# Weighing the values in four 64x64 tiles, one normalization over both banks, and a new order of the steps, in a shifted-window attention with a row attention behind it

## The chip, the cores and the metric

One core of a Trainium2 chip runs the whole program. The metric is device time in microseconds, from launch to end, as the median of several runs. The profiled execution is a separate run, whose span goes from its first to its last instruction.

## The reference, cut to what matters

The input x is [4, 64, 64, 64] (batch, rows, columns, channels), all in float32.

```python
x = x + window_attention(group_norm(x))     # first stage
x = x + row_attention(group_norm(x))        # second stage

# window_attention: roll by (-4, -4), windows of 8x8 = 64 tokens, 2 heads of 32 channels
sim = q @ k.T * 32 ** -0.5 + rel_pos_bias   # 64x64 for each window and head
sim = where(shift_mask, -inf, sim)
out = softmax(sim) @ v                      # "weighing the values"
out = out @ W_out + b_out                   # then rolled back

# row_attention, for each image row of 64 tokens
f, g, h = x @ Wf + bf, x @ Wg + bg, x @ Wh + bh     # 8, 8 and 64 channels
out = sigmoid(f @ g.T) @ h
```

group_norm takes mean and variance over all rows, all columns and pairs of neighbouring channels.

## The kernel before, in words

Two batches lie on the partitions together (2 x 64 channels = 128), so there are two pairs of batches, eight strips of eight rows in each pair, and 16 chunks (`CHUNKS`) of 512 tokens for each of two batches. Each engine has its own list of instructions, written out by hand, and engines meet only by semaphores that count finished steps. The order of the calls in each engine's block is therefore the order of the work.

**The first stage on TensorE** (lines 623 to 654, one iteration for each i from 0 to 13, then chunks 14 and 15 written out at lines 731 to 750). An iteration works on three chunks at once: queries and keys of chunk i+2 (`queries_keys`, line 505), transposes of the first half of the scores of chunk i (`transpose_scores`, line 561), scores of chunk i+1 (`scores`, line 528), transposes of the second half, transposes of the attention output of chunk i-1 (`transpose_o`, line 590), weighing of the first half of the values of chunk i (`weigh_values`, line 579), values of chunk i+2 (`values`, line 548), output projection of chunk i-1 (`project`, line 606), weighing of the second half. In iterations 1 and 2 a late chunk of x is transposed as well, into the bank of the attention output; in iterations 4 and 12 (`GN_X`, `GN_X1`) a small matmul sums a group's moments (line 475), also in that bank.

Queries and keys, scores, values and projection are matmuls on tiles of 64 rows and 64 columns, four of which lie in the array (call by call a different one). Transposes use the whole 128x128 array. Weighing uses tiles of 128 rows and 64 columns: the stationary operand is the transposed probabilities of two windows (128 tokens), the moving one is `v_bd`, 128 tokens by 66, in which each window's values stand in their own 33 columns (32 and a column of ones, which gives the sum of the probabilities) with zeros in the other window's columns.

Each pe.matmul in float32 leaves two load records and two matmul records in the trace, each transpose one of each.

**VectorE** (lines 1032 to 1056): bias added to the scores (line 963, two halves), maxima of rows (line 968, two halves), normalization of the output (`normalize_o`, a reciprocal at line 974 and a multiplication at line 976, for each half), the residual (line 987, three parts), statistics of finished chunks (line 992), and in iterations 0 to 2 statistics of the late chunks of x (line 913). In the iterations 3 and 11 it aggregates a group's statistics (lines 927, 930), in 4 and 12 it makes the group's variance (lines 936 to 940).

**ScalarE** (lines 844 to 857): moves out of PSUM (queries line 801, keys line 805 in two head-wise parts, values line 813 in two parts of 64 partitions, attention output line 825) and exponentials (line 820, two halves).

**GpSimd** (lines 443 to 458): normalized input of chunk i+3 (line 401), in iterations 4 and 12 the inverse root of a variance by Newton steps of one column (lines 408 to 422), the subtraction of maxima (line 438, two halves), and later the normalized input of the second stage, x1n (line 431).

**The second stage** (lines 757 to 772) has 16 chunks again: h of chunk i+1 (`project_h`, line 684), f and g of chunk i+2 (`project_fg`, line 668), the residual transposed into the output's bank (line 713), gates times h added (line 726), gate scores of chunk i+1 (line 698). VectorE adds h's bias (line 1060), spreads f (line 1000) and copies the output (line 1069). The second half of the chunks needs the moments of the second pair of batches: statistics in VectorE (lines 1076, 1084, 1092), aggregation (line 1094), matmul (line 772), variance (line 1096), root in GpSimd (line 456), x1n of chunk 8.

## Time and profile before

| | |
|---|---|
| median of 3 runs | 171.62 us (171.09 to 172.6) |
| the profiled execution's own time | 171.57 us |
| its span | 169.8 us |
| busy PE, PE's loads | 157.1 us (93%), 120.2 us (71%) |
| busy DVE, ACT, POOL | 134.5 us (79%), 113.1 us (67%), 90.6 us (53%) |
| granted TensorE clock, mean | 1.000 |

PE is TensorE's matmuls, PEld its loads of the stationary operand, which run beside matmuls, DVE is VectorE, ACT ScalarE, POOL GpSimd. L561 is line 561 of the kernel. Busy time of PE includes the way of a matmul through the array, so that matmuls overlap in it: the distance between the starts of two groups tells how long one holds the engine, the duration of a record doesn't. In a row of the timeline the first number is the start, the second the length of the merged group, x16 the number of instructions in it, and brackets tell how long the engine stood idle before and what ended that.

### The profile page before, as it was taken

How to read it: one execution, taken by the hardware profiler on the slowest of the kernel's cores; microseconds unless marked ns; L12 is line 12 of the kernel's file. 1: busy time of each engine (PE TensorE's matmuls, PEld its weight loads, DVE VectorE, ACT ScalarE, POOL GpSimd, SP SyncE). 2: the span in 40 equal slices, each digit the busy share in tenths (PEclk: the TensorE clock that was granted, in tenths of full speed). 3: DMA queues.
4: the chain of work that ended last, by engine and by line, in shares of the span. 5: the costliest groups of instructions: out<-in, count | busy, mean ns of one | idle time of the engine just before them, and what ended most of it. 6: DMA issues, size and time to landing. Idle time of an engine off the chain costs nothing.

```text
span 169.8 us, 8333 instructions
## 1 busy us (share of the span) xinstructions
PE 157.1 (93%) x3632; PEld 120.2 (71%) x3632; DVE 134.5 (79%) x306; ACT 113.1 (67%) x195; POOL 90.6 (53%) x171
## 2 busy tenths in 40 slices
PE   4877899999999999999999999999999999999990
PEld 4856686777678677777767776787668687877680
DVE  0457898999999797797779899799899877776751
ACT  2443889798778779779777867865844654646350
POOL 8999825843856964674485478557131653130000
PEclk9999999999999999999999999999999999999999
DMA  6996960000000000000000000000004344434434
GB/s 132 217 178 137 232 152 13 13 13 0 4 4 0 4 4 4 4 0 4 4 6 0 4 4 0 4 4 0 4 19 111 77 106 99 109 84 113 108 89 124
DMA packets 35765, 9.26 MB, mean 55 GB/s; under 512 B 35696, under 2 KB 35696, under 8 KB 35728
## 3 DMA queue, kind: packets, MB, share of 16 engines
q1 hardware_dynamic: 32768, 7.94, 21.6%
q10 hardware_dynamic: 2640, 0.66, 2.0%
q8 instruction: 29, 0.48, 1.2%
q0 software_dynamic: 320, 0.12, 0.4%
q14 instruction: 8, 0.07, 0.1%
HBM read 4.52 MB, written 4.19 MB: 51 GB/s over the span
## 4 chain that ended last, share of the span: by engine, by line
PE 66%; DVE 14%; SPq 5%; POOL 4%; ACT 4%; issue 3%; DMA 2%; POOLq 0%
PE s_bank L528 9%; PE pt_bank L561 8%; PE o_bank L579 8%; PE qk_bank L505 7%; SPq L297 5%; PE pt_bank L726 5%; PE o_bank L668 5%; PE pt_bank L713 4%; PE qk_bank L684 4%; PE s_bank L698 4%; PE s_bank L548 3%; PE pt_bank L606 3%; PE o_bank L590 3%; DVE scores_s L963 2%; DMA x_in<-in_x_dram 2%
## 5 line engine op out<-in xcount | busy, mean ns | idle before, releaser
L438 POOL TENSOR_TENSOR scores_s<-scores_s,row_max 128x512 f32<-128x512 f32 x32 | 32.8, 1045 | 33.9 <-DVE row_max L968 33.9
L963 DVE TENSOR_TENSOR scores_s<-s_bank,score_bias 128x512 f32<-128x512 f32 x32 | 20.7, 686 | 9.5 <-PE s_bank L528 9.3
L866 ACT ACTIVATE g_bd<-o_bank,bias_fg 32x256 f32<-32x256 f32 x30 | 14.0, 467 | 17.5 <-DVE f_bd L1000 17.1
L820 ACT ACTIVATE probs_t<-pt_bank 128x512 f32<-128x512 f32 x32 | 19.0, 596 | 7.9 <-PE pt_bank L561 7.9
L579 PEld LDWEIGHTS o_bank<-v_bd,probs_t 128*64 128x64 f32 x512 | 17.6, 137 | 8.4 <-issue 7.7
L805 ACT ACTIVATE k_bd<-qk_bank,bias_k_bd,head_mask 128x512 f32<-128x512 f32 x30 | 23.4, 784 | 0.0
L431 POOL TENSOR_SCALAR x1n<-image,rstd,shift 128x512 f32<-128x512 f32 x16 | 12.3, 772 | 19.2 <-PE qk_bank L684 19.1
L579 PE MATMUL o_bank<-v_bd,probs_t 128*64 128x66 f32 x512 | 22.1, 228 | 0.2 <-ACT o_t L825 0.2
L561 PE MATMUL pt_bank<-ident,scores_s 128*128 128x128 f32 x128 | 20.5, 285 | 0.6 <-POOL scores_s L438 0.6
L968 DVE TENSOR_REDUCE row_max<-scores_s 128x8 f32<-128x512 f32 x32 | 20.4, 676 | 0.0
L561 PEld LDWEIGHTS pt_bank<-ident,scores_s 128*128 128x128 f32 x128 | 13.6, 141 | 8.1 <-POOL scores_s L438 5.1
L401 POOL TENSOR_SCALAR xn<-image,rstd,shift 128x32 f32<-128x32 f32 (+1 forms) x39 | 18.4, 488 | 0.0
L505 PE MATMUL qk_bank<-xn,w_qkv_bd 64*64 64x256 f32 x256 | 17.5, 388 | 0.8 <-DVE xn L954 0.6
L528 PE MATMUL s_bank<-k_bd,q_t 64*64 64x128 f32 x512 | 17.6, 275 | 0.1
L801 ACT ACTIVATE q_t<-qk_bank,bias_qs 128x512 f32<-128x512 f32 x15 | 10.4, 690 | 10.5 <-PE qk_bank L505 10.5
L813 ACT ACTIVATE v_bd<-s_bank 64x512 f32<-64x512 f32 x26 | 15.6, 600 | 0.6 <-PE s_bank L548 0.3
L528 PEld LDWEIGHTS s_bank<-k_bd,q_t 64*64 64x64 f32 x512 | 13.9, 133 | 2.7 <-issue 2.6
L1069 DVE COPY y_out<-pt_bank 128x512 f32<-128x512 f32 x15 | 10.3, 690 | 6.2 <-PE pt_bank L726 6.2
L976 DVE TENSOR_TENSOR o_tok<-o_bank,rec_sum 128x256 f32<-128x256 f32 x32 | 13.6, 424 | 1.1
L987 DVE SCALAR_TENSOR_TENSOR image<-pt_bank,bias_o,image 128x256 f32<-128x256 f32 (+2 forms) x42 | 13.9, 386 | 0.3 <-PE pt_bank L606 0.3
L1060 DVE TENSOR_TENSOR h_tok<-qk_bank,bias_h 128x512 f32<-128x512 f32 x16 | 11.0, 688 | 3.4 <-PE qk_bank L684 3.4
L913 DVE BATCH_NORM_STATS2 stats<-image 128x6 f32<-128x512 f32 x15 | 9.8, 686 | 2.6 <-ACT image L785 2.6
(122 smaller groups left out, 297.1 us busy)
## 6 DMA issues: line engine op xcount, KB each, us to landing
out_dram<-y_out SPq DMA_DIRECT2D x27, 128.0 KB, 2.4
x_in<-in_x_dram SPq DMA_DIRECT2D x24, 128.0 KB, 3.3
x_in<-in_x_dram ACTq DMA_DIRECT2D x4, 128.0 KB, 4.4
x_in<-in_x_dram SPq DMA_DIRECT2D x8, 64.0 KB, 2.6
out_dram<-y_out SPq DMA_DIRECT2D x8, 64.0 KB, 1.7
out_dram<-y_out ACTq DMA_DIRECT2D x1, 128.0 KB, 2.4
rel_run<-in_L_conv_rel_pos_dram POOLq DMA_DIRECT2D x4, 28.2 KB, 5.5
bias_qkv<-in_L_conv_b_qkv_dram POOLq DMA_DIRECT2D x6, 0.2 KB, 2.6
```

The costliest lines, as they stand in the source:

```text
L401: pool.tensor_scalar(dst, src, rstd[0][:, pair:pair + 1], shift[0][:, pair:pair + 1], ALU.mult, ALU.add).then_inc(xn_ready, 1)
L438: pool.tensor_tensor(p, p, row_max[i % 2][:, half].unsqueeze(2).to_broadcast([P, NW, Q]), ALU.subtract).then_inc(s_shifted, 1)
L505: last = pe.matmul(qk_bank[half * HALF:(half + 1) * HALF, b, t * HT:(t + 1) * HT], w_qkv_bd[rows, t, rows], xn[i % 2][rows, half * HT:(hal ...
L528: last = pe.matmul(by_window[b * Q:(b + 1) * Q, half, n // 2, n % 2], q_t[i % 2][rows, b, n], k_bd[i % 2][rows, b, n], start=True, stop=True)
L561: last = pe.transpose(pt_bank[:, half, n * P:(n + 1) * P], scores_s[i % 2][:, half, 2 * n:2 * n + 2].rearrange("p w2 k -> p (w2 k)"), iden ...
L579: last = pe.matmul(by_window[t2 * Q:(t2 + 1) * Q, :, b, h], probs_t[i % 2][:, half, t2 * HEADS + h, b * Q:(b + 1) * Q], v_bd[i % V_BUFS][: ...
L805: act.activation(k_bd[i % 2][:, :, :, h], qk_bank[:, :, HT:T].rearrange("p b (w k) -> p b w k", k=Q), ACT.Identity, bias=bias_k_bd[:, h:h ...
L813: act.activation(v_bd[i % V_BUFS][half].rearrange("p b t h w d -> p b (t h) w d")[:, :, :, w2, 0:D], values[half, :, 0:HT].rearrange("p b ...
L820: act.activation(probs_t[i % 2][:, half].rearrange("p t q -> p (t q)"), pt_bank[:, half], ACT.Exp).then_inc(exp_done, 1)
L866: act.activation(g_bd[i % 2][f_rows], rows[g_rows], ACT.Identity, bias=bias_fg[g_rows, :]).then_inc(g_moved, 1)
L963: dve.tensor_tensor(scores_s[i % 2][:, half].rearrange("p (t2 w) k -> p t2 (w k)", t2=2), s_bank[:, half].rearrange("p (t2 x) -> p t2 x", ...
L968: dve.tensor_reduce(row_max[i % 2][:, half], scores_s[i % 2][:, half], AX_X, ALU.max).then_inc(max_ready, 1)
```

## The change

- The values of a chunk are kept as `v_tok`, 33 columns for each window and head and no zeros. Each weighing call works on a 64x64 tile: 64 tokens of one window, 33 moving columns. Row tile w2 writes bank w2. There are 32 calls for a chunk in place of 16, both halves in one step, with one semaphore step at its end.
- VectorE normalizes the whole chunk with one reciprocal and one multiplication over both banks, and takes both halves' maxima in one reduction. ScalarE moves a chunk's values in one instruction. GpSimd no longer clears `v_bd`; it sets the columns of ones alone.
- TensorE's order in an iteration becomes: queries and keys, scores, (late x, moments), transposes of o, both transposes of scores, values, weighing, projection. ScalarE's becomes queries, first keys, (late x), o, both exponentials, second keys, values. VectorE's becomes normalization of chunk i-1, residual of chunk i-2, both biases, maxima, (variance), statistics.
- In iterations 4 and 12 GpSimd makes the root behind the subtraction of maxima, no longer ahead of it.
- Chunk 14's first f/g projection goes ahead of its scores; the last transposes of o go ahead of h's projection. In the second stage four statistics in place of two stand in the loop, and the moments of the second pair of batches are taken two chunks later.

```diff
-        v_bd = [sb(f"v_bd{u}", [P, 2, WP, HEADS, 2, DS]) for u in range(V_BUFS)]
+
+        v_tok = [sb(f"v_tok{u}", [P, 2, WP, HEADS, DS]) for u in range(V_BUFS)]
...
+        o_banks = ps("o_banks", [P, 2, 512])
...
+        o_bank = o0_bank, o1_bank = o_banks[:, 0], o_banks[:, 1]
...
+        def ot_bank(i):
+            return o1_bank if i != CHUNKS - 2 else qk_bank[:, 1]
...
             for u in range(V_BUFS):
-                pool.memset(v_bd[u][:], 0.0).then_inc(v_cleared, 1)
+                pool.memset(v_tok[u][:].rearrange("p b t h d -> p (b t h) d")[:, :, D:DS], 1.0).then_inc(ones_set, 1)
...
                     normalize(i + 3)
+                if i > GN_X1:
+                    normalize_x1(i - GN_X1 - 1)
+                for half in range(2):
+                    shift_scores(i + 1, half)
                 if i in (GN_X, GN_X1):
                     n, p = (0, 1) if i == GN_X else (1, 0)
                     inverse_root(n, p)
                     make_shift(n, p)
-                elif i > GN_X1:
-                    normalize_x1(i - GN_X1 - 1)
-                for half in range(2):
-                    shift_scores(i + 1, half)
...
+                for half in range(2):
+                    pe.wait_ge(exp_done, 2 * i + half + 1)
                     for b in range(2):
-                        for t2 in range(2):
-                            last = pe.matmul(by_window[t2 * Q:(t2 + 1) * Q, :, b, h],
-                                             probs_t[i % 2][:, half, t2 * HEADS + h, b * Q:(b + 1) * Q],
-                                             v_bd[i % V_BUFS][:, b, 2 * half + t2, h], start=True, stop=True)
+                        for h in range(HEADS):
+                            for m in range(2):
+                                for w2 in range(2):
+                                    t2, rows = (m + w2) % 2, slice(w2 * HALF, (w2 + 1) * HALF)
+                                    at = ((b * 2 + half) * HEADS + h) * DS
+                                    last = pe.matmul(o_bank[w2][t2 * Q:(t2 + 1) * Q, at:at + DS],
+                                                     probs_t[i % 2][rows, half, t2 * HEADS + h, b * Q:(b + 1) * Q],
+                                                     v_tok[i % V_BUFS][rows, b, 2 * half + t2, h], start=True, stop=True)
                 last.then_inc(pv_done, 1)
...
                 queries_keys(i + 2)
+                scores(i + 1)
                 if 0 < i <= LATE:
-                    pe.wait_ge(o_ready, 2 * i - 1)
+                    pe.wait_ge(o_ready, i)
                     transpose_x(CHUNKS - LATE + i - 1)
+                if i in (GN_X, GN_X1):
+                    pe.wait_ge(o_ready, i)
+                    group_moments(*((0, 1) if i == GN_X else (1, 0)))
                 if i:
+                    transpose_o(i - 1)
                     transpose_scores(i, 0)
-                if i in (GN_X, GN_X1):
-                    pe.wait_ge(o_ready, 2 * i - 1)
-                    group_moments(*((0, 1) if i == GN_X else (1, 0)))
-                scores(i + 1)
                 transpose_scores(i, 1)
                 if i:
-                    transpose_o(i - 1)
-                else:
-                    pe.wait_ge(v1_moved, 4)
+                    values(i + 2)
                 if 0 < i <= LATE:
                     pe.wait_ge(xt_moved, CHUNKS - LATE + i)
                 if i in (GN_X, GN_X1):
                     pe.wait_ge(gn_step, GN_STEPS * (2 if i == GN_X else 3))
-                weigh_values(i, 0)
-                if i < CHUNKS - 3:
+                weigh_values(i)
+                if i == 0:
                     values(i + 2)
-                if i:
+                else:
                     if i == 1:
                         pe.wait_ge(params_out, PARAMS_OUT)
                     project(i - 1)
-                weigh_values(i, 1)
-                if i == CHUNKS - 3:
-                    values(i + 2)
...
             i = CHUNKS - 2
+            pe.wait_ge(params_row, PARAMS_ROW)
+            pe.wait_ge(q_moved, i + 2)
+            pe.wait_ge(k_moved, HEADS * (i + 2))
+            project_fg(0)
             scores(i + 1)
+            transpose_o(i - 1)
             transpose_scores(i, 0)
             transpose_scores(i, 1)
-            transpose_o(i - 1)
-            weigh_values(i, 0)
-            pe.wait_ge(params_row, PARAMS_ROW)
-            project_fg(0)
-            pe.wait_ge(ot_moved, i)
-            weigh_values(i, 1)
+            weigh_values(i)
             project(i - 1)
 
             i = CHUNKS - 1
             transpose_scores(i, 0)
             transpose_scores(i, 1)
             transpose_o(i - 1)
-            weigh_values(i, 0)
-            pe.wait_ge(ot_moved, i)
-            weigh_values(i, 1)
+            weigh_values(i)
             project(i - 1)
+            transpose_o(i)
             project_h(0)
-            transpose_o(i)
             project_fg(1)
+            project(i)
             gate_scores(0)
-            project(i)
             project_fg(2)
...
                 if 0 < i < CHUNKS - 2:
-                    if i == 3:
+                    if i == 5:
                         pe.wait_ge(gn_step, GN_STEPS * 4)
...
-                if i == 2:
+                if i == 4:
                     group_moments(1, 1)
...
+                values = pt_bank if i == 0 else s_bank
+                act.activation(v_tok[i % V_BUFS][:].rearrange("p b t h d -> p b (t h) d")[:, :, :, 0:D],
+                               values[:, :, 0:HT].rearrange("p b (n d) -> p b n d", d=D), ACT.Identity).then_inc(v_moved, 1)
...
                     exponentials(i, 0)
                 move_q(i + 2)
                 if i:
+                    move_k(i + 2, 0)
+                    if i <= LATE:
+                        move_x(CHUNKS - LATE + i - 1)
+                    move_o(i - 1)
                     exponentials(i, 0)
-                if 0 < i <= LATE:
-                    move_x(CHUNKS - LATE + i - 1)
-                move_k(i + 2, 0)
+                if i == 0:
+                    move_k(i + 2, 0)
                 exponentials(i, 1)
-                if i:
-                    move_o(i - 1)
                 move_k(i + 2, 1)
                 move_values(i + 2)
...
             i = CHUNKS - 2
+            move_o(i - 1)
             exponentials(i, 0)
             exponentials(i, 1)
-            move_o(i - 1)
...
+            def find_maxima(i):
+
+                dve.wait_ge(s_moved, 2 * i + 2)
+                dve.tensor_reduce(row_max[i % 2][:].rearrange("p half w -> p (half w)"),
+                                  scores_s[i % 2][:].rearrange("p half w k -> p (half w) k"), AX_X, ALU.max).then_inc(max_ready, 2)
+
+            def normalize_o(i):
+
+                dve.wait_ge(pv_done, i + 1)
+                o = o_banks[:, :, 0:NW * DS].rearrange("p w2 (n d) -> p w2 n d", d=DS)
+                rec = rec_sum[i % 2]
+                dve.reciprocal(rec[:], o[:, :, :, D]).then_inc(rec_ready, 1)
+                dve.wait_ge(rec_ready, i + 1)
+                dve.tensor_tensor(o_tok[i % 2][:].rearrange("p w2 b half h d -> p w2 (b half h) d"), o[:, :, :, 0:D],
+                                  rec[:].unsqueeze(3).to_broadcast([P, 2, NW, D]), ALU.mult).then_inc(o_ready, 1)
...
             for i in range(CHUNKS - 1):
                 if i:
-                    normalize_o(i - 1, 1)
+                    normalize_o(i - 1)
+                if i >= 2:
+                    if i == 2:
+                        dve.wait_ge(params_out, PARAMS_OUT)
+                    add_residual(i - 2)
+                add_bias(i + 1, 0)
+                if i == CHUNKS - 2:
+                    find_max(i + 1, 0)
+                add_bias(i + 1, 1)
+                if i < CHUNKS - 2:
+                    find_maxima(i + 1)
+                else:
+                    find_max(i + 1, 1)
+                if i in (GN_X, GN_X1):
+                    group_variance(*((0, 1) if i == GN_X else (1, 0)))
                 if 2 <= i < CHUNKS - 2:
                     x1_statistics(i - 2)
-                if i in (GN_X, GN_X1):
-                    group_variance(*((0, 1) if i == GN_X else (1, 0)))
...
-                if i == CHUNKS - 2:
-                    normalize_o(i, 1)
-                if i:
-                    if i == 1:
-                        dve.wait_ge(params_out, PARAMS_OUT)
-                    add_residual(i - 1)
                 for n in X_STATISTICS.get(i, ()):
                     x_statistics(n)
                 if i in (GN_X - 1, GN_X1 - 1):
@@ -1072,27 +1063,26 @@
             i = CHUNKS - 1
             dve.wait_ge(params_row, PARAMS_ROW)
             dve.wait_ge(mask_made, 1)
+            normalize_o(i - 1)
+            add_residual(i - 2)
             move_f(0)
-            x1_statistics(i - 3)
-            normalize_o(i, 0)
-            normalize_o(i, 1)
+            normalize_o(i)
             add_residual(i - 1)
             move_h(0)
             move_f(1)
             add_residual(i)
             move_f(2)
-            x1_statistics(i - 2)
             for i in range(CHUNKS):
                 if i + 1 < CHUNKS:
                     move_h(i + 1)
                 if 0 < i < CHUNKS - 2:
                     move_f(i + 2)
                 finish(i)
-                if i < 2:
-                    x1_statistics(CHUNKS - 2 + i)
-                if i == 1:
+                if i < 4:
+                    x1_statistics(CHUNKS - 4 + i)
+                if i == 3:
                     group_moments(1, 1)
-                if i == 2:
+                if i == 4:
                     group_variance(1, 1)
```

## Rows read from the trace of the kernel before

**Rows 1.** Page, part 4: the chain that ended last, by engine.

```profile
PE 66%; DVE 14%; SPq 5%; POOL 4%; ACT 4%; issue 3%; DMA 2%; POOLq 0%
```

**Rows 2.** Timeline, PE's weight loads, one iteration (start, us, engine, line, operation).

```profile
62.51 0.64 PEld L505 LDWEIGHTS qk_bank<-xn,w_qkv_bd 64*64 64x64 f32 x16
63.53 0.42 PEld L561 LDWEIGHTS pt_bank<-ident,scores_s 128*128 128x128 f32 x4 [0.39 <-POOL scores_s L438]
64.12 0.86 PEld L528 LDWEIGHTS s_bank<-k_bd,q_t 64*64 64x64 f32 x32 [0.17 <-issue]
65.15 0.42 PEld L561 LDWEIGHTS pt_bank<-ident,scores_s 128*128 128x128 f32 x4 [0.17 <-issue]
65.54 0.47 PEld L590 LDWEIGHTS o_bank<-ident,o_tok 128*128 128x128 f32 x4
66.17 0.55 PEld L579 LDWEIGHTS o_bank<-v_bd,probs_t 128*64 128x64 f32 x16 [0.17 <-issue]
66.79 0.56 PEld L548 LDWEIGHTS s_bank<-w_qkv_bd,xn 64*64 64x64 f32 x32
67.25 0.21 PEld L606 LDWEIGHTS pt_bank<-o_t,w_o 64*64 64x64 f32 x8
67.85 0.55 PEld L579 LDWEIGHTS o_bank<-v_bd,probs_t 128*64 128x64 f32 x16 [0.39 <-issue]
68.47 0.64 PEld L505 LDWEIGHTS qk_bank<-xn,w_qkv_bd 64*64 64x64 f32 x16
```

**Rows 3.** Timeline, the other engines in the same iteration.

```profile
63.33 1.42 POOL L401 TENSOR_SCALAR xn<-image,rstd,shift 128x448 f32<-128x448 f32 x3
...
65.29 1.29 DVE L963 TENSOR_TENSOR scores_s<-s_bank,score_bias 128x512 f32<-128x512 f32 x2 [0.83 <-PE s_bank L528]
...
65.85 0.60 ACT L820 ACTIVATE probs_t<-pt_bank 128x512 f32<-128x512 f32 x1 [0.33 <-PE pt_bank L561]
...
66.34 0.68 ACT L825 ACTIVATE o_t<-o_bank,bias_qkv 128x512 f32<-128x512 f32 x1
66.50 1.27 DVE L968 TENSOR_REDUCE row_max<-scores_s 128x8 f32<-128x512 f32 x2
...
67.26 2.05 POOL L438 TENSOR_TENSOR scores_s<-scores_s,row_max 128x512 f32<-128x512 f32 x2 [2.52 <-DVE row_max L968]
...
68.26 0.99 DVE L987 SCALAR_TENSOR_TENSOR image<-pt_bank,bias_o,image 128x256 f32<-128x256 f32 x3
```

**Rows 4.** Groups by line and shape, whole span (count, busy us, mean ns).

```profile
L813 ACT ACTIVATE v_bd<-s_bank 64x512 f32<-64x512 f32 x26 | 15.6, 600 | 0.6 <-PE s_bank L548 0.3
...
L992 DVE BATCH_NORM_STATS2 stats<-image 128x6 f32<-128x512 f32 x16 | 10.9, 683 | 0.0
...
L974 DVE RECIPROCAL rec_sum<-o_bank 128x8 f32<-128x8 f32 x32 | 6.3, 197 | 0.2 <-PE o_bank L579 0.2
...
L927 DVE BATCH_NORM_AGGREGATE mean_var<-stats 128x2 f32<-128x48 f32 x4 | 1.5, 368 | 0.1
```

**Rows 5.** Timeline, PE's weight loads: starts of iterations 4, 12 and of h.

```profile
49.86 0.64 PEld L505 LDWEIGHTS qk_bank<-xn,w_qkv_bd 64*64 64x64 f32 x16
...
98.27 0.64 PEld L505 LDWEIGHTS qk_bank<-xn,w_qkv_bd 64*64 64x64 f32 x16
...
122.84 0.56 PEld L684 LDWEIGHTS qk_bank<-w_h,x1n 64*64 64x64 f32 x32 [0.39 <-issue]
```

**Rows 6.** Timeline, GpSimd's root in iteration 4: first instruction, and the shift behind.

```profile
52.91 0.19 POOL L408 TENSOR_TENSOR root_var<-group_sq 128x1 f32<-128x1 f32 x1 [0.82 <-DVE group_sq L940]
...
56.48 1.04 POOL L438 TENSOR_TENSOR scores_s<-scores_s,row_max 128x512 f32<-128x512 f32 x1
```

**Rows 7.** Timeline, second stage: x1n of chunk 8, f/g of chunks 8, 10.

```profile
135.72 1.52 POOL L431 TENSOR_SCALAR x1n<-image,rstd,shift 128x512 f32<-128x512 f32 x2
...
140.36 0.65 PE L668 MATMUL o_bank<-x1n,w_fg 128*64 128x256 f32 x4
...
145.75 0.65 PE L668 MATMUL o_bank<-x1n,w_fg 128*64 128x256 f32 x4
```

79 lines of the change are left out of this document (19 added, 60 removed).

## The prediction

> **What bounds the kernel now.** First I read the chain of work that ended last. The reader should see that two thirds of it is PE and that no other engine comes near [rows 1]. Then I read the timeline of one undisturbed iteration on PE's load side, iteration 6, from 62.51 to 68.47 us [rows 2]: 5.96 us, every group issued as soon as the one ahead lets it. The distance from the start of one row to the next is what that group holds PE for: queries and keys 1.02, transposes of scores 0.59, scores 1.03, transposes of scores and of o together 1.02, first weighing 0.62, values 0.46, projection 0.60, second weighing 0.62; sum 5.96. So inside an iteration PE sets the time, and the others wait.
>
> Those distances hold a second thing. Four 128x128 transposes followed by a 64x64 group take 0.59, eight in a row take 1.02: four cost 0.44 and something costs 0.15. Values (64x64) followed by the projection (64x64) take 0.46; the weighing (128x64), with the same eight rounds of loads (0.55 and 0.56 busy), takes 0.62 when the next group has another shape [rows 2]. The 0.15 to 0.16 appears at every border where the tile's shape changes, seven times in an iteration (64 to 128, 128 to 64, 64 to 128, 128 to 128x64, to 64, to 128x64, to 64), and not at the two borders where it stays, though the groups behind those (projection, transposes of o) begin with a wait as well. The Trainium skill ("TensorEngine Tiling (Array Packing)", Key Properties) says that a change of tiling mode drains the engine; these rows agree, with 0.15 us each.
>
> **The change, in an iteration.** The new order is queries and keys, scores, transposes of o, both transposes of scores, values, both weighings, projection. All but the transposes have 64x64 tiles, so two borders are left of seven: 5 x 0.15 = 0.75 us gone. The work itself, each distance less its border: queries and keys 0.87, scores 0.88, three times four transposes 0.44, values 0.46, projection 0.45, and the weighing.
>
> The weighing is the unknown. Before, one half is 8 calls on 128x64 tiles, 16 records in 8 rounds over two tiles; now it is 16 calls on 64x64 tiles with 33 moving columns in place of 66, 32 records in 8 rounds over four tiles. No row has 33 columns. From below: a round that follows its columns halves from 0.058 to 0.029, so 16 rounds 0.47. From above: four narrow tiles do not run beside each other, and each record costs what one costs in the two-tile form, 0.466 / 16 = 0.029 us, so 64 of them 1.86. I take 16 x 0.058 = 0.93, as now: the weighing with 66 columns and the values with 64 take the same eight rounds (0.55 and 0.56 of loads), in four tiles as in two, and 128 columns (scores, 0.86) are far from doubling them [rows 2]. What these three have in common is the 64 weight columns, and those stay. Sum: 0.87 + 0.88 + 1.32 + 0.46 + 0.93 + 0.45 = 4.91, with 2 x 0.15 5.21 us against 5.96.
>
> The Trainium skill speaks against the tiling at this place: the same page (Performance Considerations, Instruction Overhead) says that a matmul with few columns lasts as long as one with about 60, and that a factor should not be taken from a dimension that is small already. By it the narrow rounds cost what the wide ones do, which is the value taken here; halved columns then bring nothing and only the borders pay.
>
> Does something else become late at 5.21? I lay each engine beside PE, with time 0 at the first load of queries and keys: scores at 0.87, transposes at 1.90, 2.34 and 2.78, values at 3.36, weighing at 3.82, projection at 4.75. DVE: both bias adds can start 1.17 after the scores' first load (64.12 to 65.29), so at 2.04, and end at 3.33 [rows 2, 3]; values need them at 3.36, so this is just in time. One maximum over 1024 elements, from two of 0.68 that start 0.60 apart: 1.2. Statistics 0.68, normalization of both banks as one operation on 512 elements out of PSUM, like a bias add (0.69), with a reciprocal of 0.2 or a little more, in place of two pairs of half the width; residual 0.99 [rows 3, 4]. With overlaps of 0.08 between neighbours the DVE sums to 4.8, so 0.4 are free. ACT: the first load of a transpose group to its evacuation is 0.70 (65.15 to 65.85) [rows 2, 3]; o_t (0.68) starts at 2.60; a ready neighbour starts 0.11 before the end (exponential 65.85, 0.60 long, o_t at 66.34), so the exponentials start at 3.17 and 3.66 and the second ends at 4.26. The second half of the weighing starts at 4.28 and needs it with some 0.05 of latency: 0.02 to 0.05 late. One value copy over 128 partitions replaces two over 64, 0.60 each [rows 4]: 0.6 of ACT gone, off the path, but it keeps the second key copy (to 4.9) ahead of the next queries and keys at 5.2. GpSimd's two shifts (2.05) end 1.3 before the transposes of the next iteration want them [rows 3]. I take 5.22: 0.74 saved in each iteration.
>
> **The change, outside the steady iterations** (queries and keys start now at 49.86 in iteration 4, at 62.51 in iteration 6 and at 98.27 in iteration 12; the second projection of h at 122.84 [rows 2, 5]).
>
> To 49.86: four iterations x 0.74 = 2.96, and 0.3 from one value copy less ahead of iteration 0. But normalization of chunk 0 now stands behind three statistics on DVE, 0.60 apart [rows 4], and the late transposes of x in iteration 1 write its bank. From the first load of the scores: 1.17, bias adds 1.32, maximum 1.13, statistics 1.8, normalization 0.93, 0.07 to PE: 6.4. PE comes for the bank after scores 0.88, transposes and two borders 0.74, exponentials some 0.2, weighing 0.93, values 0.46, queries and keys 0.87, scores 0.88 and a border: 5.1 to 5.2. So 1.2 is lost. The extra x evacuation on ACT delays the exponentials in two iterations, 0.1 each. Net 1.85 saved.
>
> 49.86 to 62.51, 12.65 us now, with the group's moments of the second half. The variance moves behind the maximum, and the weighing must wait for it (their bank is one): the DVE, pushed by the aggregation of the statistics (0.37 and a square of the mean [rows 4]) to start its bias adds at 2.40, ends the maximum at 4.93 and the variance at 5.2, where PE would weigh at 4.2. The iteration becomes 5.27 + 0.93 + 0.45 = 6.65. GpSimd's root moves behind the shifts: 3.57 (52.91 to 56.48) [rows 6] from 7.06, then normalization 1.42 [rows 3] to 12.05, 0.05 to PE, which queries and keys wait for; PE alone would come at 11.87. So 12.1: 0.55 saved in place of 1.5.
>
> 62.51 to 98.27: six iterations, 6 x 0.74 = 4.44 saved.
>
> 98.27 to 122.84, 24.57 now: 6.65 for the second such iteration, 5.22, then the two chunks without queries. The f/g projection first (0.58), scores 1.03, transposes 1.31, exponentials exposed 0.35, weighing 0.95, projection 0.45: to 16.7. Last chunk: 3.1, as its second shift comes 0.5 late; 0.7 for the normalization of the last chunk, which nothing covers now; then transposes 0.59, h 0.46, f/g 0.58, projection 0.60, gate 0.44, f/g 0.73 and the border: 24.05. 0.5 saved.
>
> After 122.84: two statistics fewer stand between the last residuals and the next bias adds, where PE waits for DVE; one of 0.68 [rows 4] was exposed: 0.6 saved. But the group's moments of the second half are taken two chunks later, and GpSimd's root of 3.57 and x1n hang on them. Now x1n of chunk 8 is there at 135.72 + 0.77 = 136.49 and the f/g projection of chunk 8 runs at 140.36: 3.87 to spare. Two chunks are 145.75 - 140.36 = 5.39 [rows 7]. So PE waits 5.39 - 3.87 = 1.5, up to 1.9 by the longer chunks in which the group lies; I take 1.7. Net 1.1 lost.
>
> Sum: 1.85 + 0.55 + 4.44 + 0.5 - 1.1 = 6.2 us. The profiled execution took 171.57 for a span of 169.8, 0.05 off the median of 171.62; 171.6 - 6.2 = **165.4 us**.
>
> **Rivals.** (1) The exponentials come late in each iteration: ACT's instructions do not overlap by the 0.1 that I count, and the second ends at 2.60 + 0.68 + 0.60 + 0.60 = 4.48 [rows 3], 0.25 late, 13 times: 3.3 us, 168.7. For: no slack is left at that wait. Against: the o_t at 66.34 starts before the exponential ahead of it has ended. (2) Narrow rounds follow their columns: the weighing costs 0.47; then the exponentials bound the iteration at 5.0, 13 x 0.22 = 2.9 more: 162.5. For: wide groups do follow columns. Against: equal rounds at 64 and 66. (3) Slower: the four narrow tiles do not overlap. 64 records at 0.029 are 1.86, 0.93 more in each of 16 chunks: 14.9, 180.3. It decides against the change from 6.2 / 16 = 0.39 us more, a weighing of 1.32 or 0.021 a record. Against: values, 64 columns in four tiles, need 0.0146 a record. The Trainium skill ("TensorE: Matmul & The Clock Gate", Part 1) names about 25 ns as the least distance of two matmuls however narrow; 64 of them would be an estimate of 1.6 us, hence about 176, but the values' records here follow each other in less. (4) The 0.15 is not the shape's but the wait's at a group's start: then the new iteration with eight groups in place of nine saves 0.15, 5.81, and the losses outside stay: 165.4 + 13 x 0.59 = 173.1. Against: two groups begin with a wait and have no gap.
>
> **How the numbers follow.** Forecast 0.60, (1) 0.14, (2) 0.10, (3) 0.07, (4) 0.05; 0.04 for the group's iterations and the wait for x1n costing some 5 us more than worked out, about 170.5, no change. One per cent (1.7 us) is about what a measurement here can tell. Faster by over 1%: 0.60 + 0.14 + 0.10 = 0.84; within, with (4): 0.05 + 0.04 = 0.09; slower, (3): 0.07. The range holds the forecast and rivals (1) and (2): 162 to 169.
>
> **What would show it.** Right: in a steady iteration two gaps of 0.15 on the load side, starts of queries and keys 5.2 apart, the weighing's 64 records in 0.93 or a little more; PE idle for the DVE's variance in two iterations, for GpSimd's x1n once in the second stage by 1.7. Wrong: the weighing at 1.3 or above; iterations at 5.5 with PE waiting for exponentials; gaps that remain where shapes are equal. No wait for x1n of chunk 8 would make the time about 163.7.

## The result, and the profile after

The changed kernel took 170.55 us in the median of four runs (168.8 to 170.56), the kernel before 172.11 beside it (171.09 to 172.65): a ratio of 0.989, 95% interval 0.984 to 0.993. It is faster by 1.1%. The forecast was 165.4 with a range of 162 to 169: the direction holds, the size does not, and the result lies outside the range. The profiled execution of the changed kernel took 170.56 us for a span of 168.8. The intervals here and below leave out disturbed executions, which the medians hold; in run 4 below these are four of six, its profiled execution among them.

The page of the changed kernel, its queue of instructions and its chain by engine, answers [rows 1]:

```profile
q8 instruction: 33, 0.54, 1.4%
...
PE 64%; DVE 19%; SPq 5%; issue 4%; POOL 2%; DMA 2%; ACT 1%; DVEq 0%; POOLq 0%
```

PE has given little of the chain away, DVE has gained 5 points and "issue" one. The first line will matter below: instructions come in 33 packets of 0.54 MB / 33 = 16 KB; the page of the kernel before has 29. These are PE's: 8288 records of its loads and matmuls in 33 packets, and 7264 in 29, are 250 to 251 a packet. The timeline of PE's weight loads answers [rows 2, 5]: a pause in iteration 2, the start and the weighing of iteration 4, the whole of iteration 7, a pause in iteration 9, then the last chunks (iteration 12 starts at 95.73).

```profile
39.14 1.05 PEld L521 LDWEIGHTS s_bank<-k_bd,q_t 64*64 64x64 f32 x31
40.92 0.13 PEld L521 LDWEIGHTS s_bank<-k_bd,q_t 64*64 64x64 f32 x1 [0.74 <-issue]
...
50.18 0.83 PEld L498 LDWEIGHTS qk_bank<-xn,w_qkv_bd 64*64 64x64 f32 x16
...
56.38 1.02 PEld L575 LDWEIGHTS o_banks<-v_tok,probs_t 64*64 64x64 f32 x64 [1.88 <-DVE group_sq L926]
...
68.11 0.83 PEld L498 LDWEIGHTS qk_bank<-xn,w_qkv_bd 64*64 64x64 f32 x16
68.97 1.05 PEld L521 LDWEIGHTS s_bank<-k_bd,q_t 64*64 64x64 f32 x32
70.20 0.42 PEld L586 LDWEIGHTS o_banks<-ident,o_tok 128*128 128x128 f32 x4 [0.17 <-issue]
70.59 0.90 PEld L551 LDWEIGHTS pt_bank<-ident,scores_s 128*128 128x128 f32 x8
71.67 0.56 PEld L538 LDWEIGHTS s_bank<-w_qkv_bd,xn 64*64 64x64 f32 x32 [0.18 <-DVE scores_s L949]
72.18 1.05 PEld L575 LDWEIGHTS o_banks<-v_tok,probs_t 64*64 64x64 f32 x64
73.11 0.24 PEld L602 LDWEIGHTS pt_bank<-o_t,w_o 64*64 64x64 f32 x8
...
83.00 0.92 PEld L575 LDWEIGHTS o_banks<-v_tok,probs_t 64*64 64x64 f32 x53
84.55 0.25 PEld L575 LDWEIGHTS o_banks<-v_tok,probs_t 64*64 64x64 f32 x10 [0.63 <-issue]
...
112.32 1.05 PEld L575 LDWEIGHTS o_banks<-v_tok,probs_t 64*64 64x64 f32 x64 [0.69 <-issue]
...
117.65 0.42 PEld L586 LDWEIGHTS o_banks<-ident,o_tok 128*128 128x128 f32 x4 [1.09 <-DVE o_tok L969]
...
121.06 0.56 PEld L675 LDWEIGHTS qk_bank<-w_h,x1n 64*64 64x64 f32 x32 [0.39 <-issue]
```

Iteration 7 is what was forecast. Its seven distances are 0.86, 1.23, 0.39, 1.08, 0.51, 0.93 and 0.28, sum 5.28 us against 5.96 before; there are two gaps of 0.17 and 0.18, both where the tile's shape changes; the weighing's 64 records in four narrow tiles hold PE for 0.93. But two other kinds of line have no counterpart before. The second part of a group of one shape stands 0.74 or 0.63 us behind the first, with "issue" as the releaser: PE waited for no semaphore. And the weighing of iteration 4 waits 1.88 us for a tiny product on DVE. Window by window, iterations 7, 9 and 10 (length, then busy time of each engine, granted clock):

```profile
68.11:73.39 5.28, 5.28 (x169) 4.73 (x165) 4.87 (x10) 4.19 (x8) 3.45 (x6) 1.00 0.03 6
...
78.66:84.95 6.29, 5.78 (x168) 4.98 (x164) 5.02 (x10) 4.51 (x8) 4.20 (x7) 1.00 0.01 3
84.95:90.39 5.44, 5.44 (x170) 5.10 (x165) 4.95 (x9) 3.96 (x7) 2.82 (x5) 1.00 0.01 3
```

The clock is full in all of them, so the extra 1.01 us of iteration 9 is not the clock's. The other engines, in the timeline: iteration 4, then 7, then the second stage; they answer [rows 3, 6, 7].

```profile
55.27 2.04 POOL L431 TENSOR_TENSOR scores_s<-scores_s,row_max 128x512 f32<-128x512 f32 x2 [2.02 <-DVE row_max L959]
55.30 1.03 DVE L926 TENSOR_TENSOR group_sq<-group_mean 128x1 f32<-128x1 f32 x1
57.28 0.19 POOL L401 TENSOR_TENSOR root_var<-group_sq 128x1 f32<-128x1 f32 x1
...
70.33 1.29 DVE L949 TENSOR_TENSOR scores_s<-s_bank,score_bias 128x512 f32<-128x512 f32 x2 [0.27 <-PE s_bank L521]
71.48 1.08 ACT L805 ACTIVATE probs_t<-pt_bank 128x512 f32<-128x512 f32 x2
71.72 1.22 DVE L959 TENSOR_REDUCE row_max<-scores_s 128x16 f32<-128x1024 f32 x1
...
138.91 2.27 POOL L424 TENSOR_SCALAR x1n<-image,rstd,shift 128x512 f32<-128x512 f32 x3
139.73 0.65 PE L658 MATMUL o_banks<-x1n,w_fg 128*64 128x256 f32 x3 [1.76 <-POOL x1n L424]
```

Both bias adds end at 71.62 and the values begin at 71.67, just in time as worked out; both exponentials end at 72.56, before the weighing's second half. The f/g projection of chunk 8 waits for x1n, 1.76 us by this line. And a product of 128x1 elements takes 1.03 us, within 0.03 us of the time of GpSimd's first shift beside it. By groups of one shape, whole span (the first two answer [rows 4]):

```profile
L799 ACT ACTIVATE v_tok<-s_bank 128x512 f32<-128x512 f32 x14 | 8.7, 618 | 1.0 <-PE s_bank L538 1.0
L967 DVE RECIPROCAL rec_sum<-o_banks 128x16 f32<-128x16 f32 x16 | 4.0, 249 | 2.8 <-PE o_banks L575 2.8
L926 DVE TENSOR_TENSOR group_sq<-group_mean 128x1 f32<-128x1 f32 x4 | 2.4, 589 | 0.0
```

A value copy over 128 partitions costs what one over 64 did (0.62 against 0.60), as assumed. The mean of 0.589 for the product is of four: two are short, two take 1.03.

Where the expected time went, stage by stage (us):

| stage | before | forecast | after | missed |
|---|---|---|---|---|
| to iteration 4 | 49.9 | 48.0 | 50.2 | 2.2 |
| iterations 4, 5 | 12.65 | 12.1 | 12.66 | 0.6 |
| iterations 6 to 11 | 35.76 | 31.32 | 32.89 | 1.6 |
| iteration 12 to the second h | 24.57 | 24.05 | 25.33 | 1.3 |
| the rest of the span | 46.9 | 48.0 | 47.7 | -0.3 |

The sum of the last column, 5.4, is the miss of 5.2 to within the rounding. Two theories came of this. A: PE ran out of instructions; the changed kernel has 64 more records of matmuls and weight loads in an iteration, and does them in less time. B: the pauses belong to the narrow tiles, the new order, or to what other engines and transfers do there. Beside both stands the late variance in iterations 4 and 12.

### The profile page after: what moved, and what is told of

Same layout as the page of the kernel before. It is cut to its first block, busy times and chain, and to the rows that moved or that the text cites. A ratio compares the mean times of both kernels' runs of the same rounds, so it can differ in the third digit from the quotient of the medians.

```text
span 168.8 us, 9283 instructions
## 1 busy us (share of the span) xinstructions
PE 148.9 (88%) x4144; PEld 124.8 (74%) x4144; DVE 131.9 (78%) x258; ACT 104.0 (62%) x180; POOL 87.8 (52%) x165
## 4 chain that ended last, share of the span: by engine, by line
PE 64%; DVE 19%; SPq 5%; issue 4%; POOL 2%; DMA 2%; ACT 1%; DVEq 0%; POOLq 0%
PE o_banks L575 8%; PE s_bank L521 7%; PE qk_bank L498 6%; PE pt_bank L551 6%; SPq L296 5%; PE pt_bank L717 5%; PE o_banks L658 5%; PE pt_bank L704 5%; DVE scores_s L949 5%; PE qk_bank L675 4%; PE o_banks L586 4%; DVE row_max L959 4%; PE s_bank L689 3%; PE pt_bank L602 3%; PE s_bank L538 3%
## 5 line engine op out<-in xcount | busy, mean ns | idle before, releaser
L852 ACT ACTIVATE g_bd<-o_banks,bias_fg 32x256 f32<-32x256 f32 x30 | 14.0, 467 | 17.5 <-DVE f_bd L993 17.1
L575 PE MATMUL o_banks<-v_tok,probs_t 64*64 64x33 f32 x1024 | 19.1, 221 | 4.7 <-DVE group_sq L926 3.5
L575 PEld LDWEIGHTS o_banks<-v_tok,probs_t 64*64 64x64 f32 x1024 | 17.4, 134 | 5.9 <-DVE group_sq L926 3.7
L789 ACT ACTIVATE q_t<-qk_bank,bias_qs 128x512 f32<-128x512 f32 x15 | 10.3, 688 | 17.8 <-PE qk_bank L498 17.8
L805 ACT ACTIVATE probs_t<-pt_bank 128x512 f32<-128x512 f32 x32 | 17.4, 596 | 2.0 <-PE pt_bank L551 1.9
L521 PEld LDWEIGHTS s_bank<-k_bd,q_t 64*64 64x64 f32 x512 | 16.1, 133 | 3.3 <-issue 2.2
L394 POOL TENSOR_SCALAR xn<-image,rstd,shift 128x32 f32<-128x32 f32 (+1 forms) x39 | 18.4, 487 | 0.1
L959 DVE TENSOR_REDUCE row_max<-scores_s 128x16 f32<-128x1024 f32 x14 | 17.1, 1220 | 1.4
L551 PE MATMUL pt_bank<-ident,scores_s 128*128 128x128 f32 x128 | 16.9, 274 | 0.0
L498 PEld LDWEIGHTS qk_bank<-xn,w_qkv_bd 64*64 64x64 f32 x256 | 11.3, 133 | 2.8 <-issue 1.0
L810 ACT ACTIVATE o_t<-o_banks,bias_qkv 128x512 f32<-128x512 f32 x15 | 10.3, 686 | 4.0 <-PE o_banks L586 3.3
L993 DVE SCALAR_TENSOR_TENSOR f_bd<-o_banks,bias_fg,batch_mask 128x512 f32<-128x512 f32 x15 | 11.2, 745 | 1.7 <-PE o_banks L658 1.7
```

What stands on the lines that cost most here:

```text
L394: pool.tensor_scalar(dst, src, rstd[0][:, pair:pair + 1], shift[0][:, pair:pair + 1], ALU.mult, ALU.add).then_inc(xn_ready, 1)
L498: last = pe.matmul(qk_bank[half * HALF:(half + 1) * HALF, b, t * HT:(t + 1) * HT], w_qkv_bd[rows, t, rows], xn[i % 2][rows, half * HT:(hal ...
L521: last = pe.matmul(by_window[b * Q:(b + 1) * Q, half, n // 2, n % 2], q_t[i % 2][rows, b, n], k_bd[i % 2][rows, b, n], start=True, stop=True)
L551: last = pe.transpose(pt_bank[:, half, n * P:(n + 1) * P], scores_s[i % 2][:, half, 2 * n:2 * n + 2].rearrange("p w2 k -> p (w2 k)"), iden ...
L575: last = pe.matmul(o_bank[w2][t2 * Q:(t2 + 1) * Q, at:at + DS], probs_t[i % 2][rows, half, t2 * HEADS + h, b * Q:(b + 1) * Q], v_tok[i % V ...
L805: act.activation(probs_t[i % 2][:, half].rearrange("p t q -> p (t q)"), pt_bank[:, half], ACT.Exp).then_inc(exp_done, 1)
```

## The experiments

| run | edit | us (runs) | against before, 95% interval |
|---|---|---|---|
| 1 | changed, empty instructions (a repeat) | 169.63 (6) | 0.983 to 0.992 |
| 2 | changed, wide tiles | 171.28 (12) | 0.991 to 0.999 |
| 3 | changed, variance ahead of the maxima | 167.63 (6) | 0.971 to 0.980 |
| 4 | changed, moments of the second stage early | 170.0 (6) | 0.969 to 0.982 |
| 5 | before, empty instructions (a repeat) | 171.76 (12) | 0.996 to 1.005 |
| 6 | changed, product with a scalar | 167.9 (6) | 0.973 to 0.984 |
| 7 | changed, group's chain early | 167.51 (6) | 0.969 to 0.978 |
| 8 | 7 and 4 together | 166.25 (6) | 0.961 to 0.971 |
| 9 | before, 96 waits more in an iteration | 292.0 (4) | 1.691 to 1.709 |
| 10 | changed, 48 waits more in an iteration | 251.45 (4) | 1.452 to 1.470 |
| 11 | changed, 128 waits at the start | 180.88 (4) | 1.049 to 1.060 |
| 12 | 8, moments behind the scores | 165.01 (6) | 0.958 to 0.967 |
| 13 | before, matmuls split in two | 175.19 (4) | 1.011 to 1.025 |
| 14 | changed, matmuls split in two | 182.11 (4) | 1.050 to 1.066 |
| 15 | before, matmuls split in four | 190.73 (4) | 1.090 to 1.115 |

**Run 2: order and tile apart.**

```diff
-                        for m in range(2):
-                            for w2 in range(2):
...
+                        for t2 in range(2):
+                            last = pe.matmul(by_window[t2 * Q:(t2 + 1) * Q, :, b, h],
+                                             probs_t[i % 2][:, half, t2 * HEADS + h, b * Q:(b + 1) * Q],
+                                             v_tok[i % V_BUFS][:, b, 2 * half + t2, h], start=True, stop=True)
```

Expected: 

> The changed kernel's order, normalization and maxima, but the weighing goes back to 128x64 tiles with 66 columns (16 calls in a chunk in place of 32). Left out: the values of the second window of each pair are not put into their own columns, so the output is not the reference's; the buffers are set to one, which takes GpSimd some 2.8 us in the head. By the prediction's step a border between tile shapes costs 0.15 us and the narrow rounds cost what the wide ones do: two borders come back, a steady iteration goes from 5.27 to 5.57 us. Theory A (pauses are missing instructions): with 1000 instructions of PE fewer the pauses of 0.7 us inside groups are gone, so iterations 7 to 11 are equal. Sum: 13 x 0.3 = 3.9 us longer less 2 to 2.5 us of pauses: about 172. If instead the tile, not the order, gave the gain, iterations are near 5.96; if the order gave all, near 5.27 and the time near 168.

Measured: every iteration from 5 to 11 lasts 5.51 or 5.52 us, where 5.57 was expected. In the timeline of PE's weight loads:

```profile
71.79 0.56 PEld L538 LDWEIGHTS s_bank<-w_qkv_bd,xn 64*64 64x64 f32 x32 [0.19 <-DVE scores_s L948]
72.42 1.01 PEld L573 LDWEIGHTS o_banks<-v_tok,probs_t 128*64 128x64 f32 x32
73.50 0.21 PEld L600 LDWEIGHTS pt_bank<-o_t,w_o 64*64 64x64 f32 x8
```

Values hold PE for 0.63 and the weighing for 1.08, in place of 0.51 and 0.93 in the narrow form: 0.12 and 0.15 for the two borders, nothing else. So of 0.69 us saved in an undisturbed iteration the order gave 0.44 and the tile 0.25, and the tile only by its borders. No iteration of this kernel from 2 on has a pause; it has 29 packets of instructions, like the kernel before.

**Runs 3 and 6: the variance.** Run 3 moves it ahead of the maxima, run 6 leaves it and changes one instruction:

```diff
-                dve.tensor_tensor(group_sq[n][:, p, 1:2], mean, mean, ALU.mult).then_inc(gn_step, 1)
+                dve.tensor_scalar(group_sq[n][:, p, 1:2], mean, mean, None, ALU.mult).then_inc(gn_step, 1)
```

Expected of run 3: 

> The changed kernel with one edit: DVE works out the group's variance right behind the two bias adds and ahead of the maxima, in both iterations that have one. Theory A: the weighing of iterations 4 and 12 waits 1.88 and 1.86 us for the variance because it stands behind the maxima, and its last product takes 1.03 us in place of 0.15 because GpSimd's shift runs beside it. Then both waits go, the product is back at 0.15, what is left is some 0.3 us of later maxima: iteration 4 goes from 7.41 to 5.6 to 6.0, 3 us saved in all, about 167.5. Theory B: something else of these iterations is late next (GpSimd's root still behind the shifts, then normalization of x two iterations on): iteration 4 shorter but 5 or 6 longer by as much, time within 1 us of 170.5.

Expected of run 6: 

> The changed kernel with one instruction in another form: the square of the group's mean is made by an operation with one tensor and one scalar per partition, in place of a product of two tensors. Same place, same order, same result. Theory A: the product of two tensors in SBUF is held up while GpSimd's subtraction of two tensors runs beside it (1.03 us, to within 0.04 us of the end of the first shift, in place of 0.15); the other form is not. Then it takes 0.1 to 0.25 us, the weighing of iterations 4 and 12 starts 0.85 us earlier, 1.7 us saved, 168.8. Theory B: any DVE operation at this place waits as long, for instance for the write of the mean behind it. Then it stays at 1.0 and the time at 170.5.

Measured in run 6, timeline of iteration 4:

```profile
54.80 2.04 POOL L431 TENSOR_TENSOR scores_s<-scores_s,row_max 128x512 f32<-128x512 f32 x2 [2.02 <-DVE row_max L959]
54.83 0.21 DVE L926 TENSOR_SCALAR group_sq<-group_mean 128x1 f32<-128x1 f32 x1
55.09 1.02 PEld L575 LDWEIGHTS o_banks<-v_tok,probs_t 64*64 64x64 f32 x64 [1.06 <-DVE group_sq L926]
```

The same place, the same shift beside it, 0.21 us in place of 1.03; the wait of the weighing falls from 1.88 to 1.06, iterations 4 and 12 from 7.41 and 7.39 to 6.59. Theory A of run 6 is shown: it was the form with two tensors. Iteration 5 gave 0.44 of the gain back (5.69 in place of 5.25), as PE waited for xn there. The Trainium skill ("SBUF — State Buffer", SBUF: two separate sides) says that a DVE operation with two SBUF inputs and a GpSimd operation that reads SBUF share one pair of ports under an exclusive lock, so that the later one stands still for the whole of the earlier; these rows agree, with 0.88 us for a product of 128x1. But not every such operation of GpSimd holds the product up. In run 12 below it runs beside the normalization of x, which reads one tensor and takes its factors one per partition (timeline from 51.6 to 51.9 us; its second instruction lasts from 51.67 to 52.03):

```profile
51.68 0.18 DVE L926 TENSOR_TENSOR group_sq<-group_mean 128x1 f32<-128x1 f32 x1
51.32 0.71 POOL L394 TENSOR_SCALAR xn<-image,rstd,shift 128x32 f32<-128x32 f32 x2
```

It ended at 51.86, not at 52.03. Here only GpSimd's operation on two tensors did the harm, and the measurement decides.

Run 3: iterations 4 and 12 fall to 5.50, and the product is back at 0.15. Both theories hold in part: iteration 5 became 6.82, with 0.71 us of a pause and this wait (timeline, start of iteration 6):

```profile
61.65 0.64 PEld L498 LDWEIGHTS qk_bank<-xn,w_qkv_bd 64*64 64x64 f32 x16 [1.04 <-POOL xn L394]
```

That is the root behind the shifts, which the prediction had placed there. In the changed kernel iteration 4 was so late itself that it hid this.

**Run 4: the moments of the second stage.** The statistics of the last four chunks, the moments and their waits go back two chunks:

```diff
-                if i < 4:
-                    x1_statistics(CHUNKS - 4 + i)
-                if i == 3:
+                if i < 2:
+                    x1_statistics(CHUNKS - 2 + i)
+                if i == 1:
```

Expected: 

> The changed kernel with the statistics of the last four chunks and the group's moments of the second stage back at their old places (two chunks earlier). Theory A, the prediction's step: the f/g projection of chunk 8 waits 1.98 us for x1n because the moments come two chunks later; the old places remove that wait and bring back two statistics of 0.68 us, of which one stood on the path: 1.3 us less, about 169.2. Theory B: PE waits for something else at the same place or later in the second stage (the output's copies, the f/g evacuations), so the wait moves and the time stays within 0.5 us of 170.5.

Measured: the f/g projection of chunk 8 starts without a wait. From the second h to the end of the span run 4 takes 47.6 us, of which 1.36 are two pauses (0.54 ahead of 146.43 and 0.82 ahead of 158.88), so 46.2 without them, and the changed kernel, which has no such pause there, 47.7: 1.5 saved, 1.3 expected. Run 8 gives the same by the median: 166.25 against the 167.51 of run 7, 1.26.

**Runs 1 and 5: repeats.** Empty instructions were to shift the program (run 1) and to raise the number of instructions (run 5).

Expected of run 1: 

> The changed kernel with 128 empty instructions at the start of PE's program, ahead of its first wait, where PE has nothing to do yet. Theory A: the pauses inside groups that wait for no semaphore (40.16 us, 0.76; 83.81 us, 0.73; the long scores at 79.5) are PE waiting for its own instructions, which come in pieces of 16 KB. Then each pause is tied to a place in the program where a piece ends, and with the program shifted by about half a piece (some 2 us of a steady iteration) the pauses lie at other instructions, inside other groups, or vanish; the sum of them may change by up to 2 us, time 168.5 to 171. Theory B: the pauses hang on what the other engines or the transfers of data do at that moment. Then iterations 2 and 9 stay the long ones (6.62 and 6.29 us between starts of queries and keys) with the pause at the same instruction, and the time stays at 170.5.

Expected of run 5: 

> The kernel before, with nothing of the change, but with two empty instructions of PE behind every call of queries and keys, scores, values and weighing: 112 more in an iteration, so that PE works through about as many instructions in a us as in the changed kernel (some 64). Theory A: PE runs out of instructions; the pauses of 0.4 to 0.9 us inside groups come with the number of instructions alone. Then the kernel before, whose iterations are all 5.96 to 6.4, gets such pauses, each ending some 1.3 us behind the end of a transfer of the queue that brings instructions, as in every run so far; 2 to 5 of them, 1 to 4 us. Theory B: the pauses come from the narrow tiles or the new order. Then iterations stay equal, at 5.96 or longer by a fixed amount that the empty instructions cost themselves.

They test nothing of this: the empty instructions are not in the program that the chip ran, and the queue brings 33 and 29 packets as without them. As repeats they still tell two things. The kernel before has equal iterations in both executions (5.96 from 6 to 11, to 0.01). The changed kernel does not repeat: iterations 2 and 9, 6.62 and 6.29 us in its first profile, are 5.78 and 5.28 in run 1, and the pause in iteration 0, 0.28 in the first profile, is 0.82.

**Runs 9, 10, 11: more instructions by waits.** PE waits again for a semaphore that is long set.

Expected of run 9: 

> The kernel before, with nothing of the change, but with PE waiting again, four times behind every call of scores, values and weighing, for a semaphore that was set at the start. Unlike empty instructions these stay in the program: 96 more instructions in an iteration, so that PE takes some 61 a us. What one costs PE itself no trace shows. Theory A (PE runs out of instructions): the transfers of the instruction queue rise from 29 to 35, and the iterations, all 5.96 to 6.4 before, get pauses of 0.3 to 1 us in single groups, at different places in each iteration, each ending 1.2 to 1.5 us behind the end of such a transfer. Theory B (the narrow tiles or the new order make the pauses): the iterations stay equal among themselves, at 5.96 or longer by what the waits cost.

Expected of run 10: 

> The changed kernel with two more waits for a semaphore long set behind every call of scores and weighing, 48 more instructions of PE in an iteration (some 72 a us). Theory A: more pauses than the two to four of the changed kernel's loop, in most iterations, at shifting places; if instructions come at a bounded rate, the iterations have a floor of that rate, 6 us or so. Theory B: the same two or three pauses as before, at the same instructions, with all iterations longer by one amount.

Expected of run 11: 

> The changed kernel with 128 instructions more at the start of PE's program, waits for a semaphore that is set at once, where PE has nothing to do yet. Empty instructions in the first run of this kind were not in the program that the chip ran, so that run was a repeat of the changed kernel; these are. Theory A: the pause inside the scores of iteration 2 (0.5 to 1.0 us in seven of eight executions with this program ahead of it) moves to another group, as the pieces in which instructions come now end at other places of the program. Theory B: it stays in the scores of iteration 2. The time is 168.5 to 171 by either.

Runs 9 and 10 missed. The edits write twice as many waits (192 and 96 in an iteration, 256 in run 11), and the trace has one record for two of them: 1536, 768 and 128 more than without. Such a record costs PE 0.08 to 0.1 us: iterations of 13.55 us for 96 of them (7.6 us more, with the granted clock at 0.75 in such an iteration), 10.3 for 48 (5.0 more, at 0.83), so that a part of both is the clock's, and in run 11 the first queries and keys start at 28.38 in place of 18.4 to 18.8, some 10 us for 128. PE was slowed far below the rate in question. Run 11 keeps the loop as it is. Its iteration 2 has no pause (5.76), but iteration 1 has one in the weighing (0.33) and iteration 7 one in the scores (0.55). By itself that doesn't tell a shift from chance, since run 1 has other iterations long as well; counted in instructions, behind run 15, it does.

**Runs 13, 14, 15: more instructions by smaller matmuls.** Wide calls are cut by columns, same tiles, weights and order, for instance:

```diff
-                        for b in range(2):
+                        for c in (0, P):
+                            for b in range(2):
...
-                            last = pe.matmul(qk_bank[half * HALF:(half + 1) * HALF, b, t * HT:(t + 1) * HT],
+                                last = pe.matmul(qk_bank[half * HALF:(half + 1) * HALF, b, t * HT + c:t * HT + c + P],
```

Expected of run 13: 

> The kernel before, with nothing of the change, but every call of queries and keys, scores and projection is split into two with half the columns: the same columns, weights and tile shapes, 112 more records of matmuls and weight loads in an iteration. 64 columns in four tiles follow their columns as the values do, so the split itself should cost little: scores 64 records at 0.0146 are 0.93 in place of 0.88. PE then takes about 380 instructions in 6.0 us, 63 a us, as the changed kernel does. Theory A (PE runs out of instructions): the transfers of the instruction queue rise from 29 to 36, and two or more of iterations 2 to 11 get a pause of 0.3 to 1 us in one group, each ending 1.2 to 1.6 us behind the end of such a transfer; in the two executions of the kernel before there is none in these iterations. Theory B (narrow tiles or the new order make the pauses): all iterations of one kind stay equal, 6.0 to 6.1.

Expected of run 14: 

> The changed kernel with the same split: 112 more records of PE in an iteration, some 440 instructions in 5.4 us, 82 a us. Theory A: nearly every iteration gets a pause, and the mean iteration is well above the 5.27 of the undisturbed one by more than the 0.1 that the split costs, for instance 6 us. Theory B: iterations of 5.3 to 5.4 with the same two or three pauses as without the split.

Expected of run 15: 

> The kernel before with a finer split: queries and keys and the projection in four, the scores in two; 208 more records of matmuls and weight loads in an iteration, 472 in all, with the same columns, tiles and order. In the run with the coarser split the iterations took 6.18 us with 376 records, 61 a us, without a pause; the changed kernel takes 328 in 5.27 us, 62 a us, with a few; with the split it took 440 in 6.49 us, 68 a us, with a pause in every iteration. Theory A (records come to PE at no more than some 68 a us): 472 records in 6.2 to 6.3 us would be 75 a us, so most iterations of the kernel before get a pause now and their mean is 6.9 us; pauses end 1.2 to 1.6 us behind the end of a transfer of the instruction queue. Theory B (narrow tiles or the new order are needed): iterations of 6.2 to 6.4, all equal.

Run 13 missed theory A's number: 36 packets, but the iterations from 6 to 11 last 6.18 us each, with no pause; there are three elsewhere. Run 14 hit: a pause in every iteration. Three of its windows (records of matmuls and of loads stand in brackets):

```profile
72.58:79.55 6.97, 5.75 (x230) 5.28 (x224) 4.96 (x10) 4.25 (x8) 3.50 (x6) 1.00 0.02 5
79.55:86.46 6.91, 5.93 (x231) 5.45 (x225) 4.98 (x10) 4.21 (x8) 3.81 (x7) 1.00 0.01 2
...
92.64:98.92 6.28, 5.92 (x230) 5.34 (x223) 4.92 (x10) 4.28 (x8) 3.05 (x5) 1.00 0.02 5
```

PE stands idle for 0.4 to 1.2 us in each, at full clock (the 230 and 224 records of the first are the iteration's 220 of each kind and a few of its neighbours'). Run 15 decides. It is the kernel before, with wide tiles and the old order, and its windows from 6 to 11 are:

```profile
72.26:79.58 7.32, 7.23 (x241) 6.42 (x237) 5.12 (x13) 4.76 (x8) 3.08 (x6) 1.00 0.02 4
79.58:87.09 7.51, 7.23 (x240) 6.42 (x236) 5.12 (x13) 4.75 (x9) 3.42 (x6) 1.00 0.02 4
87.09:93.94 6.85, 6.85 (x240) 6.17 (x236) 5.12 (x13) 4.76 (x9) 3.43 (x6) 1.00 0.02 5
...
100.79:107.64 6.85, 6.85 (x240) 6.17 (x236) 5.12 (x13) 4.76 (x9) 3.44 (x6) 1.00 0.02 5
107.64:114.95 7.31, 7.12 (x241) 6.30 (x237) 5.12 (x13) 4.77 (x9) 3.44 (x6) 1.00 0.02 4
```

Three equal iterations of 6.85 show what the split itself costs (more than the 6.2 to 6.3 that I expected); the other three are 0.5 to 0.7 longer. In the second of them the pause stands inside the scores, in the timeline:

```profile
81.66 1.01 PEld L530 LDWEIGHTS s_bank<-k_bd,q_t 64*64 64x64 f32 x57 [0.17 <-issue]
83.09 0.31 PEld L530 LDWEIGHTS s_bank<-k_bd,q_t 64*64 64x64 f32 x7 [0.42 <-issue]
```

So neither the narrow tiles nor the new order is needed: more instructions alone bring the pauses to a kernel that had none in these iterations. By records, 376 in 6.18 us (61 a us, run 13) bring none; 328 in 5.27 (62, the changed kernel) a few; 472 in 6.85 (69, run 15) one in half of the iterations; 440 in some 5.5 (80, run 14, an iteration less its pauses) one in each, which makes them 6.49 in the mean. There is no sharp limit in this rate.

That the pause is the wait for an instruction is read from the transfers. In the window from 81.7 to 83.3 us of the changed kernel, ahead of its pause in iteration 9, the list of DMA queues has one line:

```profile
q8 instruction: 1, 0.02, 5.4%
```

5.4% of 16 engines for 1.6 us is one packet of 1.4 us; it starts at 81.8 and ends at 83.2, and PE goes on at 84.55, 1.36 behind its end. In the fifteen profiled executions without runs 9 and 10 there are 56 gaps of a quarter of a us or more between PE's loads inside a group, from 17 us on, that no semaphore explains; each one ends 1.2 to 1.6 us behind the end of such a packet, though these come at least 3.3 us apart.

The places of the pauses say the same. In iteration 2 of run 3 the pause splits the scores as it did in the changed kernel, behind 31 of 32 loads (timeline):

```profile
40.08 0.13 PEld L521 LDWEIGHTS s_bank<-k_bd,q_t 64*64 64x64 f32 x1 [0.73 <-issue]
```

Count PE's records of loads and matmuls from the start of its program. In the changed kernel and the seven runs that leave this number as it is (1, 3, 4, 6, 7, 8, 12), 27 of the 56 gaps stand behind only seven records, 726, 1250, 3866, 4912, 7534, 8056 and 8318, which lie whole multiples of 262 apart, to 3 records. In run 11 they stand behind 1374, 3208 and 6874, 262 or a multiple apart again, but this row of places is shifted by 137 against the other, about half a packet for 128 instructions more: theory A of run 11. So pauses stand where one packet ends and the next begins, and theory B, by which other engines or transfers make them, is out. Whether such a place shows a pause hangs on how far the packet is ahead: from iteration 6 to 11 PE comes to a place 3.8 to 5.5 us behind the end of a packet in the kernel before, 2.0 to 3.3 in run 13, 1.4 to 2.6 in the changed kernel and 1.3 to 1.5 in run 14, where each is a pause or close to one. Why one packet comes later than another of the same program stays open.

The Trainium skill ("Runtime: NRT & Kernel Launch", Instruction fetch mechanics) has the packets as well, blocks of 16 KiB with 256 instructions that the sequencer fetches ahead, and says that crossing a block's border is mostly hidden, since instructions are issued more slowly than they arrive. Of the kernel before the loop agrees; in the changed one it isn't hidden, at 0.3 to 0.7 us a gap in the first profile and up to 1.0 in run 8, and the measurement decides.

**Runs 7, 8, 12: the group's chain.** DVE's variance stands ahead of the bias adds and GpSimd's root ahead of the shifts in all three; in run 7 PE takes the moments ahead of the scores, in run 12 behind them; runs 8 and 12 have the early moments of run 4.

```diff
+                if i in (GN_X, GN_X1):
+                    group_variance(*((0, 1) if i == GN_X else (1, 0)))
                 add_bias(i + 1, 0)
```

Expected of run 7: 

> The changed kernel with the group's chain earlier: PE takes the moments between queries and keys and the scores, DVE the variance ahead of the bias adds, GpSimd the root ahead of the shifts. Theory: the variance left out of the path removes 1.9 us twice, as in the run with the variance ahead of the maxima (5.49 in place of 7.41), and the root, some 3.6 us from 2.0 behind the iteration's start, ends before the next normalization of x, so the wait of 1.04 us for xn in the next iteration goes as well. Against it: two more changes of tile shape (0.3), bias adds and maxima 0.35 later. Iterations 4 and 5 together 10.9 to 11.4 (12.66 in the changed kernel, 12.10 with the variance alone), in all 167.0. Rival: the shifts behind the root come too late (root to 5.6, shifts to 7.7, PE wants the first at 7.2 or so) and iteration 5 gets 0.5 longer for each: 168.

Expected of run 8: 

> The kernel of the run before this one, with the statistics and the moments of the second stage two chunks earlier as well. If the two parts add up, the wait for x1n of chunk 8 (1.95 us) goes at the price of one statistic of 0.6 to 0.7: 1.2 less than the run before, about 165.8. If the second stage then waits elsewhere, no less than 0.5 below it.

Expected of run 12: 

> The changed kernel with the moments of the second stage early, the variance ahead of the bias adds and the root ahead of the shifts, but PE takes the group's moments behind the scores, where it did. In the run with the moments ahead of the scores PE waited 0.81 us for the normalization of o that stood behind the aggregation on DVE, and changed the tile's shape twice more. Theory: that wait is covered by the scores here, the variance is there when the bias adds can start, so iterations 4 and 12 are 5.5 to 5.7 in place of 6.18 and 6.5 to 6.8: 1.2 to 1.8 saved against the kernel with both parts, about 164.8. Rival: the root, now from 2.5 to 6.1 behind the iteration's start, makes the shifts so late that iteration 5 waits for them: no gain, 166.

Run 7: iterations 4 and 5 are 6.18 and 5.27, 11.45 together (10.9 to 11.4 expected), in all 167.51; the wait for xn is gone. Run 8: 166.25, 165.8 expected. Run 12: 165.01, 164.8 expected; iteration 4 is 5.82, and 12 is 6.67 with a pause of 0.68 in it. Iteration 4 in the timeline:

```profile
51.05 0.30 PEld L468 LDWEIGHTS o_banks<-mean_var,pair_avg 128*128 128x128 f32 x2 [0.17 <-issue]
51.19 0.51 PEld L586 LDWEIGHTS o_banks<-ident,o_tok 128*128 128x128 f32 x4
51.66 0.90 PEld L551 LDWEIGHTS pt_bank<-ident,scores_s 128*128 128x128 f32 x8
53.11 0.56 PEld L538 LDWEIGHTS s_bank<-w_qkv_bd,xn 64*64 64x64 f32 x32 [0.55 <-DVE scores_s L949]
53.57 1.05 PEld L575 LDWEIGHTS o_banks<-v_tok,probs_t 64*64 64x64 f32 x64
```

The weighing waits no more; what is left is 0.55 at the values, for bias adds that stand behind the variance. The rival fell: the root ran from 51.99 to 55.6, the shifts until 57.6, and iteration 5 still takes 5.27. This version beats both kernels: 0.962 of the kernel before, where the changed one has 0.989, some 4.6 us less (5.5 by the medians, which were not taken side by side).

## Why the prediction was right and wrong

Right, with their sizes: 0.15 us for each change of tile shape (0.12 and 0.15 when two come back); narrow rounds cost what wide ones do (0.93 forecast, 0.93 measured); bias adds just in time, exponentials not late; the iteration at 5.28 against 5.22; the wait for x1n at 1.8 to 2.0 against 1.7, and its removal worth 1.5. Rivals 1 to 4 all fell: no exponential was late in a steady iteration, the rounds did not shrink, the tiles overlap, the borders pay. The last case, 0.04 for some 5 us more in the group's iterations and at x1n, has the time but not the place: there it was 1.5.

Wrong, the first and largest: the step that takes the saving of one undisturbed iteration and gives it to each of them. It rests on PE being able to work without end at the rate of the new iteration, since in [rows 2] every group follows the one ahead; but those rows are at 264 records in 5.96 us, 44 a us, and the change asks for 62. Lost to pauses in the profiled execution: 0.75 in iteration 2, 0.37 in iteration 0, 1.01 in iteration 9, 0.23 in 10 and 11, and 0.7 at the transposes of x at 25.77, where PE starts 0.75 behind DVE's release (0.05 in run 1) and 1.33 behind the end of a packet, behind record 462, which is one of the places above (726 less 264): 3.0 of 5.2 us. No term of the sum and no rival has them, so the range did not either.

Second, a term that was mis-sized: "ends the maximum at 4.93 and the variance at 5.2". The maximum ended at 5.01, the variance at 6.15. The three small operations were priced by rows where GpSimd was idle; the move put the last one beside its shift. 0.75 in each of two iterations (7.40 in place of 6.65), of which 0.2 came back in iteration 5.

Third, smaller terms from iteration 13 on, 0.7 together: 5.60 from its start to the f/g projection in place of 5.22; in chunk 14 1.98 from the first transposes to the weighing in place of 1.81, and 0.63 for the projection in place of 0.45. (The terms listed for this stretch add up to 16.54, not 16.7; the sum holds one border of 0.15 that it doesn't name, and 1.81 has it.) The last normalization was exposed by 1.09 in place of 0.7, but that chunk was shorter ahead of it, 3.77 with it against 3.8. Some 0.4 of the miss ahead of iteration 4 stay unexplained: the first queries and keys start at 18.79, before at 18.30; in the other profiles of the changed kernel's start it is 18.4 to 18.7, in those of the start before and in run 2 17.9 to 18.3.

Which of the places show a pause differs from one execution to the next (runs 1 and 3, with the same PE program in the loop, have other iterations long), so a single profile doesn't tell their sum to better than 1 us or so.

## What to carry to other kernels

Beside the work of an engine stands the number of its instructions: where a change cuts a matmul into smaller ones and shortens the loop as well, divide the instructions by the time, compare with a stretch that ran without a pause, and look at the queue that brings them and at how far its packets are ahead of the engine. A tiny operation that is moved costs what the engine beside it makes of it, so look up what runs on GpSimd at its new place before pricing it by its old row. A chain of small steps across three engines belongs as early in the order as its inputs allow; that alone, in run 7, was worth more here than the change (1.5% against 1.1%).

## What was not expected of the hardware

- PE's sequencer ran dry in straight code without a branch, for 0.3 to 1.5 us a time; the end of the pause lies 1.2 to 1.6 us behind the end of a 16 KB packet.
- A record of waits for a semaphore that is long set (two waits of the program) costs PE 0.08 to 0.1 us: 128 ahead of all work at 0.08, 48 among small matmuls at 0.1, there with a lower clock.
- After a wait of 1.7 to 1.9 us for the variance TensorE's clock fell in three of the profiled executions and not in others. Run 4, iterations 4 and 5 (the column behind the engines is the granted clock):

```profile
49.61:57.03 7.42, 5.67 (x171) 4.96 (x167) 6.65 (x17) 4.50 (x8) 5.30 (x9) 1.00 0.01 2
57.03:63.95 6.92, 6.92 (x168) 5.73 (x164) 4.80 (x9) 3.84 (x7) 4.22 (x13) 0.75 0.01 2
```

  At the start of iteration 5 four loads of queries and keys come every 0.43 us in place of 0.21, the lower level of 1.2 GHz, and the iteration takes 6.92 in place of 5.25. In runs 11 and 14 the same follows the wait in iteration 12 (0.77 from 111.71 to 118.65 us, 0.79 from 114.13 to 120.20). So such a wait can cost 1.7 us more than its length; in runs 7 and 12, which don't have it, no iteration of the profile shows this.
